# A flamingo block on one core: the chain from the last attention to the first expert product, in another form

## The chip, the cores and the metric

The kernel runs on one core of one Trainium2 chip. The metric is the device time of one execution in microseconds (us); the time before is the median of three runs. A profiled execution of the same kernel gives the trace that is read here.

## The reference

```
x = x + tanh(g_xattn) * xattn(layernorm(x), ctx, bias, mask)     # 2 x 2048 tokens of 512, 16 heads, 77 keys
x = x + tanh(g_ffn)   * ffn(layernorm(x))
ffn(h):                                    # 8 experts of 512 -> 2048 -> 512, top 1, capacity 640
    probs = softmax(h @ gate_w.T + gate_b);  idx = argmax(probs);  top_prob = max(probs)
    pos   = cumsum(one_hot(idx), axis=tokens)[idx] - 1;  keep = pos < capacity
    buf[idx, pos] = h                      # tokens are dispatched to the slots of their expert
    eout  = relu(buf @ w1 + b1) @ w2 + b2
    out   = eout[idx, pos] * top_prob * keep
```

The place of a token depends on the counts of all tokens before it, so the last tokens can be placed only when their gate is known, and an expert can start only when its rows are complete.

## The kernel before

**Phase A** works through 16 groups of 256 tokens (two tiles of 128) as a pipeline: scores and softmax of one group, attention and output projection of the group before, gate, counts and dispatch of the group before that. What is left after the loop is written out in `tail()` of each engine, for the three bodies `last`, `after` and `end`. In them group 14 (the one before the last) and group 15 (the last) are finished.

For a group the chain is: projection on TensorE, residual on VectorE (`residual`, after GpSimd's `base` has added the output bias to the row that SyncE loaded), layer norm (`stats_of_rows` on VectorE, `scale_row` on GpSimd, `normalise2` on ScalarE), eight transposes on TensorE (`h2_t`) with two copies on ScalarE (`h2T_copy`), eight small matmuls for the gate logits (`gate_logits`), six small operations on VectorE (`gate`) that end in the one-hot matrix `oh`, three on GpSimd (`count`, which keeps the running counts in `run`), two matmuls for the cumulative counts (`count_tokens`), two operations on VectorE (`cumulative`), two on GpSimd (`mix`), one on VectorE (the slot number), and last the scatter of the rows by GpSimd into `dispatched_rows` in DRAM (`dispatch`, two indirect DMAs of 128 rows).

A matrix product of phase A or B is done as three products of rounded parts (`three`). So every weight is split into an upper part (a ScalarE copy to the rounded type) and a lower part (a VectorE subtraction, `split1` for W1, `split2` for W2; one quarter of an expert's weight is 128 x 2048). The first two quarters of expert 0 are loaded early, and the tail holds places for their splits.

**Between the phases** SyncE waits for all scatters and stores and for the plan (how many blocks of 128 rows each expert has, made by VectorE from the total counts), raises `phase_b`, and loads the rows of expert 0 (5 blocks, of which as many are used as the plan says; here 4). A block is scaled (`first_rows`), turned by four transposes on TensorE (`first_turn`), and split into `hBT0h` on ScalarE (`first_upper`) and `hBT0l` on VectorE (`first_lower`). Then TensorE does the first four units of the first expert (`first_units`; a unit is 128 hidden columns by all rows: 12 matmuls of 512 columns for 4 blocks).

**Phase B** goes over the experts in quarters: products with W1 (`units`), relu on ScalarE and split on VectorE (`hidden`), products with W2 (`down`).

## Time and profile before

| what | value |
|---|---|
| median of three runs | 1161.72 us (1158.61 to 1162.26) |
| the profiled execution | 1157.66 us, span 1155.9 us |
| TensorE busy | 1088.1 us, 94% of the span |
| VectorE, ScalarE, GpSimd busy | 685.4, 523.9, 319.9 us |
| mean granted TensorE clock | 0.977 of full speed |

The span is the time from the first to the last instruction; the profiled execution's own time is 1.76 us more, and lies 4.06 us under the median of the runs. A granted clock of 1.00 is 2.4 GHz, 0.50 is 1.2 GHz.

### The profile page before, as it was taken

What the parts mean: (1) busy time and instruction counts of PE and PEld (TensorE: products, weight loads), DVE (VectorE), ACT (ScalarE), POOL (GpSimd) and SP (SyncE); (2) the same over time, 40 slices, a digit from 0 to 9 for tenths busy, and PEclk for the clock granted to TensorE, in tenths of its full rate; (3) what the DMA queues carried; (4) which work ended last, traced back from release to release, by engine and by line L of the source; (5) the groups of instructions that cost most, each with busy time, mean ns of one, the idle gap of its engine ahead of it and who ended that gap; (6) DMA issues with size and microseconds to landing.
All of it is one profiled execution on the core that took longest, in us unless ns stands there. A gap on an engine that the chain in (4) does not pass through costs nothing.

```text
span 1155.9 us, 20379 instructions
## 1 busy us (share of the span) xinstructions
PE 1088.1 (94%) x6864; PEld 990.0 (86%) x6864; DVE 685.4 (59%) x1196; ACT 523.9 (45%) x810; POOL 319.9 (28%) x401
## 2 busy tenths in 40 slices
PE   6889999999999999849999999999999999999996
PEld 5689999999999998637888889988989999998885
DVE  4477777777777777634346653356633453335773
ACT  5465555666666655432334543226423322333541
POOL 4335666666666666420001000010000010001000
PEclk9989999999999999959999999999999999999998
DMA  9841222222222211232326552227452224224640
GB/s 335 292 146 56 74 74 74 91 74 73 81 79 76 81 60 46 98 111 101 128 75 211 175 160 71 91 100 246 145 166 74 75 89 155 74 74 176 218 139 17
DMA packets 66316, 135.18 MB, mean 117 GB/s; under 512 B 4011, under 2 KB 4153, under 8 KB 66165
## 3 DMA queue, kind: packets, MB, share of 16 engines
q1 hardware_dynamic: 61269, 120.31, 30.6%
q0 software_dynamic: 4720, 12.83, 2.9%
q8 instruction: 89, 1.46, 0.5%
q14 instruction: 62, 0.51, 0.1%
q10 hardware_dynamic: 176, 0.07, 0.0%
HBM read 101.42 MB, written 34.49 MB: 118 GB/s over the span
## 4 chain that ended last, share of the span: by engine, by line
PE 86%; issue 3%; DVE 3%; ACT 2%; POOL 1%; DMA 1%; ACTq 0%; DVEq 0%; POOLq 0%; SPq 0%
PE sc L1766 12%; PE sc L1768 12%; PE sc L1767 12%; PE acc L1766 12%; PE acc L1768 11%; PE acc L1767 11%; PE tp L1788 4%; PE sc L1813 2%; PE tp L1828 1%; PE tp L1768 1%; PE tp L1767 1%; PE tp L1766 1%; PE tp L1866 1%; PE tp L2040 1%; ACT ctxTh L968 1%
## 5 line engine op out<-in xcount | busy, mean ns | idle before, releaser
L1140 ACT ACTIVATE hid<-sc,b1T 128x320 f32<-128x320 f32 (+2 forms) x169 | 88.2, 524 | 316.6 <-PE sc L1768 240.2
L845 POOL DMA_INDIRECT out_dram<-xr x27 | 27.0, 1000 | 613.2 <-DVE xr L1669 607.6
L1610 DVE CAST hidT1h<-hid 128x256 fp32r<-128x256 f32 (+2 forms) x64 | 24.6, 385 | 141.7 <-ACT hid L1140 136.2
L692 POOL TENSOR_TENSOR s<-s,mx 128x1232 f32<-128x1232 f32 x32 | 72.4, 2263 | 46.9 <-DVE mx L1353 46.8
L701 POOL TENSOR_TENSOR s<-s,rden 128x1232 f32<-128x1232 f32 x32 | 72.1, 2254 | 32.3 <-DVE rden L1402 32.3
L1766 PE MATMUL acc<-xnTl,WqTh 128*128 128x256 f32 x256 | 74.8, 292 | 1.6 <-DVE xnTl L1410 1.6
L1768 PE MATMUL acc<-xnTh,WqTh 128*128 128x256 f32 x256 | 72.3, 283 | 0.0
L1767 PE MATMUL acc<-xnTh,WqTl 128*128 128x256 f32 x256 | 72.3, 282 | 0.0
L1610 DVE CAST hidT0h<-hid 128x256 fp32r<-128x256 f32 (+2 forms) x64 | 24.9, 390 | 78.8 <-ACT hid L1140 78.7
L930 ACT ACTIVATE PT0h<-tp 128x512 fp32r<-128x512 f32 x48 | 28.5, 595 | 83.1 <-PE tp L1788 83.0
L1766 PE MATMUL sc<-hBT0l,W11h 128*128 128x320 f32 (+2 forms) x192 | 61.7, 322 | 1.7 <-ACT hid L1140 1.5
L1788 PE MATMUL tp<-ident,s 128*128 128x128 f32 x384 | 59.0, 278 | 2.9 <-DVE PT0l L1345 2.0
L1767 PE MATMUL sc<-hBT0h,W11l 128*128 128x320 f32 (+2 forms) x192 | 61.1, 318 | 0.0
L1768 PE MATMUL sc<-hBT0h,W11h 128*128 128x320 f32 (+2 forms) x192 | 61.1, 318 | 0.0
L1766 PE MATMUL sc<-hBT0l,W10h 128*128 128x320 f32 (+2 forms) x180 | 58.8, 327 | 2.1 <-DVE hBT0l L1622 2.0
L1767 PE MATMUL sc<-hBT0h,W10l 128*128 128x320 f32 (+2 forms) x180 | 58.1, 323 | 0.0
L1768 PE MATMUL sc<-hBT0h,W10h 128*128 128x320 f32 (+2 forms) x180 | 58.0, 322 | 0.0
L1766 PE MATMUL acc<-WoTl,ctxTh 128*128 128x512 f32 x120 | 48.8, 406 | 7.1 <-DVE ctxTl L1364 5.2
L937 ACT ACTIVATE s<-sc 128x616 f32<-128x616 f32 x64 | 43.7, 684 | 23.6 <-PE sc L1768 23.6
L1766 PE MATMUL acc<-W21l,hidT1h 128*128 128x512 f32 x128 | 50.7, 396 | 3.3 <-DVE hidT1l L1612 1.8
L1788 PEld LDWEIGHTS tp<-ident,s 128*128 128x128 f32 x384 | 46.5, 145 | 5.3 <-issue 4.2
L1766 PE MATMUL acc<-W20l,hidT0h 128*128 128x512 f32 x128 | 50.5, 394 | 0.3 <-issue 0.3
(295 smaller groups left out, 3646.8 us busy)
## 6 DMA issues: line engine op xcount, KB each, us to landing
raw_w<-in_L_ffn_w_dram SPq DMA_DIRECT2D x64, 1024.0 KB, 6.6
dispatched_rows<-row SPq DMA_DIRECT2D x1, 10320.0 KB, 33.8
xr<-dispatched_rows SPq DMA_DIRECT2D x7, 1290.0 KB, 8.4
x_in<-in_x_dram SPq DMA_DIRECT2D x16, 512.0 KB, 4.8
row<-in_x_dram SPq DMA_DIRECT2D x16, 512.0 KB, 3.7
out_dram<-row SPq DMA_DIRECT2D x16, 512.0 KB, 2.8
raw_w<-in_L_xattn_Wkv_w_dram SPq DMA_DIRECT2D x2, 1024.0 KB, 9.1
b2b<-in_L_ffn_b_dram SPq DMA_DIRECT2D x8, 256.0 KB, 4.5
```

The source lines that it names most:

```text
L692: pool.tensor_tensor(st, st, mx[p][:, t, :].unsqueeze(2).to_broadcast([P, HEADS, KEYS]), ALU.subtract).then_inc(s_shifted, 1)
L701: pool.tensor_tensor(st, st, rden[p][:, t, :].unsqueeze(2).to_broadcast([P, HEADS, KEYS]), ALU.mult).then_inc(p_ready, 1)
L845: pool.indirect_dma_start(out_flat, bass.IndirectOffsetOnAxis(ap=xr[odd][:, b, C_TOK:C_TOK + 1].bitcast(I32), axis=0), xr[odd][:, b, 0:D], ...
L930: act.activation(PT[j // 3][0][:, j % 3, :], tp[bank][:, :], ACT.Copy).then_inc(pt_hi, 1)
L937: act.activation(half.rearrange("p (m k) -> p m k", m=2), sc[q][:, :, 0:QK], ACT.Copy).then_inc(scores_ready, 1)
L1140: act.activation(dst, up_out(j, k, h, alone), ACT.Relu, bias=b1T[:, bass.ds(col + j, 1)]).then_inc(hid_made, 2 // parts_of(k))
L1610: dve.tensor_copy(hi, hid_of(j, k)).then_inc(hid_hi, 1)
L1766: pe.matmul(out, cuts_a(a[0]), cuts_b(b[1]), start=first, stop=False, skip_group_check=True)
L1767: pe.matmul(out, cuts_a(a[1]), cuts_b(b[0]), start=False, stop=False, skip_group_check=True)
L1768: return pe.matmul(out, cuts_a(a[0]), cuts_b(b[0]), start=False, stop=last, skip_group_check=True)
L1788: last = pe.transpose(tp[bank][:, a * GTOK + t * P:a * GTOK + (t + 1) * P], s[p1][:, t, col:col + P], ident[:, :])
L1813: pe.matmul(sc[q][:, mm, 0:QK], ones_r[:, :], bias_parts[:, batch, :], start=True, stop=False, skip_group_check=True)
```

## The change

All of it lies between the projections of the last two groups and the first unit of expert 0.

* VectorE: the lower part of the first W1 quarter (`split1(0, 1)`) moves from between the two halves of group 15's attention output to behind group 14's gate. The splits `split1(1, 2)` and `split2(0, 1)`, which stood ahead of the first rows, move behind the first rows and behind the first four units. On ScalarE the upper part of the second W1 quarter moves ahead of the last exponential.
* The counts of group 15 are made without GpSimd: TensorE sums the running counts and the one-hot matrices directly into PSUM (`count_last`), and VectorE does the two additions of `mix` itself (`last_slots`). The totals for the plan come out of the same matmuls.
* TensorE transposes group 15 (`h2_t`) before it counts group 14.
* GpSimd adds the bias to group 15's first row tile before it scales group 14, and prepares the last rows' fields (`fields`) before their slots are known.
* The first rows come in five loads, one for each block. ScalarE scales blocks 0 and 1, VectorE blocks 2 and 3.
* The first unit is done in two halves, which wait for two and for four blocks.
* TensorE does matmuls whose result nobody reads (`keep_busy`): 20 behind the last count, 12 behind `phase_b`, 2 behind each turned block and 4 ahead of the first unit, 44 with four blocks.

```diff
 # GpSimd, tail
                 dispatch()
                 base(1)
+                _, _, _, base_after, count, mix, scale_after, dispatch, *_ = after
+                base_after(0)
                 scale_row()
-                base(0)
-                base(1)
-                scale_row()
+                base_after(1)
+                scale_after()
                 count()
                 mix()
                 dispatch()
-                count()
-                mix()
-                dispatch()
+                *_, fields, send = end
+                fields()
+                send()
 # VectorE, tail
                 ctx_lower(0)
-                split1(0, 1)
                 ctx_lower(1)
...
                 gate()
+                split1(0, 1)
                 cumulative_after()
                 slots_after()
                 gate()
-                cumulative()
-                slots_of_tokens()
+                top()
+                last_slots()
+                def last_slots():
+                    counts = last_sums()[0].rearrange("p (t e) -> p t e", t=GT)
+                    dve.wait_ge(last_counted, 1)
+                    dve.wait_ge(slot_mixed, g2 * 2)
+                    dve.scalar_tensor_tensor(cu[:, :, :], counts, float(CAP), over[:, :, :], ALU.is_gt,
+                                             ALU.mult).then_inc(cum_read, 1)
+                    dve.tensor_tensor(cs[:, :, :], counts, eoff[:, :, :], ALU.add).then_inc(cum_read, 1)
+                    dve.wait_ge(cum_read, g2 * 2 + 2)
+                    dve.tensor_tensor(cv[:, :, :], cs[:, :, :], cu[:, :, :], ALU.add).then_inc(slot_mixed, 1)
+                    dve.wait_ge(slot_mixed, g2 * 2 + 1)
+                    dve.tensor_tensor(cw[:, :, :], cv[:, :, :], oh[:, :, :], ALU.mult).then_inc(slot_mixed, 1)
+                    place()
 # TensorE
+            def keep_busy(times):
+                for _ in range(times):
+                    pe.matmul(sc[1][:, 1, 0:P], ident[:, :], ident[:, :], start=True, stop=True)
+                def count_last(done):
+                    if not done:
+                        pe.wait_ge(route_step, g2 * ROUTE_STEPS)
+                        ones_by(sums_of[:, 0:NE], run[:, :], True, False)
+                        ones_by(sums_of[:, NE:GT * NE], run[:, :], False, False)
+                        ones_by(totals, run[:, :], True, False)
+                        return
+                    pe.wait_ge(gate_step, g2 * GATE_STEPS + GATE_STEPS)
+                    ones_by(sums_of[:, NE:GT * NE], oh[:, 0, :], False, False)
+                    pe.matmul(sums_of, tri[:, :], oh[:, :, :].rearrange("p t e -> p (t e)"), start=False, stop=True,
+                              skip_group_check=True).then_inc(last_counted, 1)
+                    ones_by(totals, oh[:, 0, :], False, False)
+                    ones_by(totals, oh[:, 1, :], False, True).then_inc(count_ready, 1)
 # SyncE
-            sp.dma_start(xr[0][:, 0, :], slot_blocks[:, 0, :]).then_inc(first_block, 16)
-            sp.dma_start(xr[0][:, 1:NB, :], slot_blocks[:, 1:NB, :]).then_inc(xr_loaded[0], 16)
+            for j in range(NB):
+                sp.dma_start(xr[0][:, j, :], slot_blocks[:, j, :]).then_inc(
+                    first_loaded[j] if j < NB - 1 else xr_loaded[0], 16)
```

What stands on TensorE from group 14's gate logits to the first turned block, in the kernel before. `h` is `h2`, the normalised rows; `acc` and `sc` are PSUM banks; `gwT` is the gate's weight.

```order
L1892 MATMUL acc<-gwT,h2T 128x8 x8
L1920 MATMUL acc<-oh,tri 128x16
L1922 MATMUL acc<-pre,ones 128x16
L1828 MATMUL tp<-ident,h 128x128 x8
L1892 MATMUL acc<-gwT,h2T 128x8 x8
L1920 MATMUL acc<-oh,tri 128x16
L1922 MATMUL acc<-pre,ones 128x16
L2030 MATMUL sc<-run,ones 128x8
L485 TENSOR_LOAD plan
L485 ISA x2
L2068 MATMUL acc<-ident,hB 128x128 x4
```

The same place in the changed kernel:

```order
L1939 MATMUL acc<-gwT,h2T 128x8 x8
L1875 MATMUL tp<-ident,h 128x128 x8
L1967 MATMUL acc<-oh,tri 128x16
L1969 MATMUL acc<-pre,ones 128x16
L1976 MATMUL sc<-run,ones 128x8 x3
L1939 MATMUL acc<-gwT,h2T 128x8 x8
L1976 MATMUL sc<-oh,ones 128x8
L1986 MATMUL sc<-oh,tri 128x16
L1976 MATMUL sc<-oh,ones 128x8 x2
L1815 MATMUL sc<-ident 128x128 x20
L1815 MATMUL sc<-ident 128x128 x12
L2132 MATMUL acc<-ident,hB 128x128 x4
```

The transposes of group 15 now stand ahead of group 14's count; three more matmuls stand between that count and group 15's gate logits; 32 matmuls of `ident` by `ident` stand ahead of the first turned block, 20 of them ahead of the load of the plan and 12 behind it.

What stands on VectorE from group 14's one-hot matrix to group 15's slot numbers, in the changed kernel (before, `W10l` stood 17 rows ahead of `oh`, and `cv` and `cw` were GpSimd's):

```order
L1404 TENSOR_TENSOR oh<-wr,wm 128x16
L1338 TENSOR_TENSOR W10l<-raw_w_0,W10h 128x2048
L1465 SCALAR_TENSOR_TENSOR cu<-acc,over 128x16
L1467 TENSOR_TENSOR cs<-acc,eoff 128x16
...
L1404 TENSOR_TENSOR oh<-wr,wm 128x16
L1475 TENSOR_REDUCE exs<-ex 128x2
L1477 RECIPROCAL exr<-exs 128x2
L1499 SCALAR_TENSOR_TENSOR cu<-sc,over 128x16
L1501 TENSOR_TENSOR cs<-sc,eoff 128x16
L1503 TENSOR_TENSOR cv<-cs,cu 128x16
L1505 TENSOR_TENSOR cw<-cv,oh 128x16
L1487 TENSOR_REDUCE slot<-cw 128x2
```

The split of the first W1 quarter now follows group 14's `oh` at once, and group 15 goes from its count to its slots on VectorE alone.

What stands on VectorE from the plan to the first unit, in the changed kernel (before, `W11l` and `W20l` stood between the load of the plan and the first `hBT0l`):

```order
L490 TENSOR_LOAD plan
L490 ISA x2
L1666 COMPARE_AND_BRANCH
L1658 TENSOR_SCALAR hid<-xr 128x512
L1658 TENSOR_SCALAR spare<-xr 128x512
L1666 UNCONDITIONAL_BRANCH
L1663 TENSOR_TENSOR hBT0l<-acc,hBT0h 128x4x128 x2
L1671 COMPARE_AND_BRANCH
L1663 TENSOR_TENSOR hBT0l<-sc,hBT0h 128x4x128 x2
```

Blocks 2 and 3 (`hid` and `spare` hold them scaled) are scaled here, and no weight is split before the rows are done.

## Rows read from the trace of the kernel before

**Rows 1.** The page: busy us, share of the span, instructions, by engine

```profile
PE 1088.1 (94%) x6864; PEld 990.0 (86%) x6864; DVE 685.4 (59%) x1196; ACT 523.9 (45%) x810; POOL 319.9 (28%) x401
```

**Rows 2.** The chain of waits, 485 to 560 us: start, us, what

```profile
497.10 3.57 PE acc L1892 x16
...
510.72 0.34 SPq L606
511.11 5.27 DMA xr<-dispatched_rows
```

**Rows 3.** TensorE in order of time: start, us, instruction, idle before and releaser

```profile
481.71 0.50 PE L1766 MATMUL sc<-WoTl,qTh 128*128 128x512 f32 x1 [1.09 <-DVE qTl L1364]
...
487.29 1.03 PE L1828 MATMUL tp<-ident,h 128*128 128x128 f32 x8
...
526.52 0.40 PE L1766 MATMUL sc<-hBT0l,W10h 128*128 128x512 f32 x1
...
540.52 0.40 PE L1766 MATMUL acc<-W20l,hidT0h 128*128 128x512 f32 x1
```

**Rows 4.** VectorE in order of time, and one row of all W10l splits

```profile
463.58 1.97 DVE L1382 TENSOR_TENSOR lm<-lg,lmx 128x16 f32<-128x16 f32 x1
...
477.41 3.45 DVE L1326 TENSOR_TENSOR W10l<-raw_w,W10h 128x2048 fp32r<-128x2048 f32 x1
...
492.15 0.17 DVE L1392 TENSOR_TENSOR oh<-wr,wm 128x16 f32<-128x16 f32 x1
...
501.73 0.17 DVE L1392 TENSOR_TENSOR oh<-wr,wm 128x16 f32<-128x16 f32 x1
...
536.39 0.69 DVE L1612 TENSOR_TENSOR hidT0l<-hid,hidT0h 128x512 fp32r<-128x512 f32 x1
...
L1326 DVE TENSOR_TENSOR W10l<-raw_w,W10h x16: 2291/2293/3453, 477.4 to 1111.1; 128x2048 fp32r<-128x2048 f32 x16
```

**Rows 5.** GpSimd in order of time

```profile
461.06 4.46 POOL L701 TENSOR_TENSOR s<-s,rden 128x1232 f32<-128x1232 f32 x2 [2.75 <-DVE rden L1402]
...
477.40 1.31 POOL L717 TENSOR_TENSOR row<-row,tgbo 128x512 f32<-128x512 f32 x1
...
483.64 0.73 POOL L658 TENSOR_TENSOR row<-ve,mhalf 128x2 f32<-128x2 f32 x1 [4.93 <-DVE ve L1247]
...
484.83 0.24 POOL L663 TENSOR_SCALAR row<-nm 128x2 f32<-128x2 f32 x1 [0.19 <-POOL nm L660]
...
492.52 0.19 POOL L728 COPY pre<-run 128x8 f32<-128x8 f32 x1 [1.23 <-DVE oh L1392]
...
493.17 0.20 POOL L731 TENSOR_TENSOR run<-pre,oh 128x8 f32<-128x8 f32 x1
...
506.53 1.08 POOL L768 DMA_INDIRECT dispatched_rows<-row,slot  x1 [0.92 <-POOL tokf L761]
```

**Rows 6.** SyncE's last row load; us to landing by the page; landing of the first block, L606

```profile
479.06 0.37 SPq L549 DMA_DIRECT2D row<-in_x_dram  x1
...
raw_w<-in_L_ffn_w_dram SPq DMA_DIRECT2D x64, 1024.0 KB, 6.6
...
row<-in_x_dram SPq DMA_DIRECT2D x16, 512.0 KB, 3.7
...
DMA to landing us min/median/max: 2.7/2.7/2.7
```

**Rows 7.** Stretches: length, busy PE, PEld, DVE, ACT, POOL, granted clock, DMA share, GB/s

```profile
61.30:64.70 3.40, 3.32 (x16) 3.23 (x16) 2.23 (x11) 1.56 (x8) 0.00 (x0) 0.50 0.00 0
64.70:68.10 3.40, 3.40 (x16) 3.37 (x16) 0.74 (x2) 1.60 (x3) 0.00 (x0) 0.51 0.55 166
...
522.00:525.40 3.40, 3.31 (x8) 2.64 (x9) 0.00 (x0) 0.00 (x0) 0.00 (x0) 0.50 1.05 404
```

**Rows 8.** Plain matmuls of set-up: weight loads at half clock, matmuls at full clock

```profile
61.47 2.21 PEld L1742 LDWEIGHTS sc<-h,s 77*128 77x128 f32 x10 [0.30 <-DVE WoTl L1295]
...
15.91 4.45 PE L1726 MATMUL sc<-h2T,s 128*128 128x154 f32 x32
```

More of the change, by code:

```diff
@@ L378, in flamingo_block @@
         count_ready = sem("count_ready")
-        first_block = sem("first_block")
+        last_counted = sem("last_counted")
+        first_loaded = [sem(f"first_loaded{i}") for i in range(NB - 1)]
         xr_loaded = [sem(f"xr_loaded{i}") for i in range(2)]
@@ L425, in wait_attended, with last_sums @@
             return attended(I, q)
+        def last_sums():
+            return sc[0][:, 1, 0:GT * NE], sc[0][:, 0, 0:NE]
         def ctx_of(I):
@@ L747, in scale_row, with fields @@
                     norm_scale(g1, mv2, ve2, row[p1][:, :, C_RSTD], nm2, row[p1][:, :, C_NMR], var2, scaled2)
-                def dispatch():
+                def fields():
                     if not has(I, -2):
@@ L761, in dispatch, with send @@
                     pool.tensor_scalar(tokf[:, :], tokf[:, :], float(GTOK), None, ALU.add).then_inc(row_ready, 1)
+                def send():
+                    if not has(I, -2):
+                        return
+                    g2, p2 = num(I, -2), par(I, -2)
                     pool.wait_ge(row_ready, g2 * 3 + 3)
@@ L789, in tail @@
             def tail(last, after, end):
-                shift, divide, _, base, count, mix, scale_row, dispatch = last
+                shift, divide, _, base, count, mix, scale_row, dispatch, *_ = last
                 shift(0)
@@ L807, in tail @@
                 dispatch()
-                _, _, _, _, count, mix, _, dispatch = end
-                count()
-                mix()
-                dispatch()
+                *_, fields, send = end
+                fields()
+                send()
             def keys_lower(m):
@@ L1160, in _ @@
             first_rows(0)
+            first_rows(1)
             first_upper(0)
-            first_rows(1)
-            with act.If(n0 > 2):
-                first_rows(3)
             first_upper(1)
@@ L1465, in slots_of_tokens, with place @@
                     dve.reciprocal(exr[:, :], exs[:, :]).then_inc(top_ready, 1)
+                def place():
+                    if not has(I, -2):
+                        return
+                    g2 = num(I, -2)
                     dve.wait_ge(slot_mixed, g2 * 2 + 2)
@@ L1505, in tail @@
             def tail(last, after, end):
-                pt_lower, row_max, ctx_lower, gate, sums, _, _, residual, cumulative, slots_of_tokens, stats_of_rows = last
+                pt_lower, row_max, ctx_lower, gate, sums, _, _, residual, cumulative, slots_of_tokens, stats_of_rows, _, _ = last
                 pt_lower(0)
@@ L1519, in tail @@
                 gate()
-                pt_lower_after, _, ctx_lower, gate, _, _, _, residual_after, cumulative_after, slots_after, stats_after = after
+                pt_lower_after, _, ctx_lower, gate, _, _, _, residual_after, cumulative_after, slots_after, stats_after, _, _ = after
                 for j in range(3):
@@ L1537, in tail @@
                 gate()
+                split1(0, 1)
                 cumulative_after()
                 slots_after()
-                _, _, _, gate, _, _, _, _, cumulative, slots_of_tokens, _ = end
+                _, _, _, gate, *_, top, last_slots = end
                 gate()
-                cumulative()
-                slots_of_tokens()
+                top()
+                last_slots()
             def head(before, start):
@@ L2026, in _ @@
             tail(*tail_bodies(stages))
-            pe.wait_ge(route_step, GROUPS * ROUTE_STEPS)
-            pe.matmul(sc[0][:, 0, 0:NE], ones[:, :], run[:, :], start=True, stop=True).then_inc(count_ready, 1)
+            keep_busy(20)
             pe.wait_ge(phase_b, 1)
+            n0 = blocks_of(pe, 0)
+            keep_busy(12)
             def prepare(first, j):
@@ L2069, in first_turn @@
                 last.then_inc(hBT_full, 1)
+                keep_busy(2)
             for_blocks(pe, n0, first_turn)
+            keep_busy(4)
             pe.wait_ge(w1_ready, 1)
-            pe.wait_ge(hBT_ready, n0)
             def first_units(k):
-                for j in range(UNITS):
+                for h, (lo, hi, blocks) in enumerate({2: [(0, 2 * P, 2)], 4: [(0, 2 * P, 2), (2 * P, 4 * P, 4)],
+                                                      5: [(0, CAP // 2, 3), (CAP // 2, CAP, 5)]}[k]):
+                    pe.wait_ge(hBT_ready, blocks)
+                    out = up[:, h, 0:CAP // 2] if k == NB else up[:, 0, lo:hi]
+                    for c in range(DC):
+                        last = three(out, W1[0], hBT[0], lambda z: z[:, c, 0:P], lambda z: z[:, c, lo:hi],
+                                     c == 0, c == DC - 1)
+                    if k == NB or hi == k * P:
+                        last.then_inc(up_full, 2 // parts_of(k))
+                for j in range(1, UNITS):
                     unit(0, 0, 0, j, k, False)
```

73 lines of the change are left out of this document (43 added, 30 removed).

## The prediction

> **What bounds the kernel now.** I read the page first: TensorE is busy for 94% of the span [rows 1], so time can only be won where it waits. The busy tenths by slice put the one long hole between the phases, and there I read the chain of waits [rows 2]: group 15's gate logits end at 497.10 + 3.57 = 500.67, the first row load is issued at 510.72, and the rows are there at 516.4. Then I read the engines in order of time. TensorE's first unit ends at 526.52, where the second begins, and from there to 540.52 it does 60 matmuls of 512 columns in 14.0 us, 0.233 each, without a wait [rows 3]. So whatever moves the end of the first unit moves the end of the kernel by as much, if nothing later becomes late. I cut the chain in four: to the end of group 15's gate logits (500.67), to the first scatter (506.53, [rows 5]: 5.86 us), to the first row load (510.72: 4.19 us), and to the end of the first unit (526.52: 15.80 us).
>
> **To the gate logits of group 15.** The split out of the projections ends a wait of 1.09 us on TensorE [rows 3], where the second half of the attention output stood behind a split of 3.45 us [rows 4]. Little of that arrives. GpSimd now adds the bias to group 15's first rows before it scales group 14. These rows are loaded from 479.06 on and take 3.7 us [rows 6], to 482.76; the addition takes 1.3, as at 477.40, and the scaling 1.43 (483.64 to 485.07) [rows 5], so it ends at 485.5, 0.4 later than before. ScalarE's 1.5 us behind it let the transposes start at about 487.1, against 487.29 [rows 3]. Group 14's gate is at most 0.15 earlier; its one-hot matrix, ready before at 492.32 [rows 4], is ready at about 492.15.
>
> Now the split stands right behind it: 2.29 us [rows 4], 492.1 to 494.4. Group 14's three small count operations on GpSimd would start about 0.2 after the matrix, and take 0.85 together (492.52 to 493.37 before, [rows 5]). Do the two run side by side? The rows say no. The subtraction `lm` at 463.58 takes 1.97 us where it takes 0.17 elsewhere, and ends as GpSimd's 4.46 us of softmax division end (465.52) [rows 4, 5]. The split at 477.41 takes 3.45 instead of 2.29, and the bias addition on GpSimd began at 477.40 for 1.31 [rows 4, 5]: VectorE lost 1.16 us, about what was left of it. These rows show VectorE waiting for a GpSimd operation that began first; none shows the reverse. Bounds for GpSimd's wait are thus 0 and 2.0 us. I take 2.0, since the two never overlapped and here the split comes first. (The Trainium skill, page "SBUF — State Buffer", section "SBUF: two separate sides", states it in both directions: a VectorE operation with two SBUF inputs and a GpSimd operation that reads SBUF share a port pair that whoever starts first holds for its whole length. By that rule the count is held and the sum is the -4.3 below; by the direction alone that the rows show it would be -6.1.)
>
> So the counts end at about 495.35, and TensorE counts group 14 at 495.5. An eight-column product costs 3.57 / 8 = 0.45 us here, at half clock [rows 2]: two for the count (to 496.4), three new ones for the running sums (to 497.7), eight gate logits (3.57, to 501.3). The transposes of group 15 lie ahead, inside the wait. **Term 1: 501.3 against 500.67, +0.6.** On VectorE, group 14's cumulative sum is queued behind the split, but needs the count at 496.4, after the split's end. SyncE's third load of W1 waits for the split too, and the last rows' store behind it: issued at about 495, with 6.6 us for a megabyte and 3.7 for half of one [rows 6] one after the other, it is over by 505.3, before the scatter.
>
> **To the first scatter.** Six operations on VectorE give the matrix, 1.23 us (500.67 to 501.90, [rows 2, 4]). Before, 4.63 us followed to the scatter: GpSimd, TensorE, VectorE, GpSimd, VectorE, and three field operations on GpSimd. Now TensorE follows (0.15 to start, two products of 0.45, some 0.15 to the end: 1.2), then five VectorE operations with steps of 0.2 (0.9), then the scatter 0.92 behind its last condition [rows 5]: 4.25 in all. The fields lie beside it. **Term 2: 4.25 against 5.86, -1.6.** The scatter starts at 505.5. From there the way to the first load stays (4.19 us; the plan's five operations end earlier), so that load is issued at 509.7, 1.0 earlier.
>
> **To the end of the first unit.** Two things run side by side. The rows: one block landed in 2.7 us [rows 6], four together 5.7 us after the first issue [rows 2]; single loads are then some (5.7 - 2.7) / 4 = 0.75 apart, and the fourth lands at 514.65. Scaled, turned and split, it would let the second half of the unit start at about 517.1 and end at 518.6. The dummies: TensorE begins the first of 44 at 504.4, behind four more products. Each shows as two records, as the gate's eight products show as sixteen. At half clock a weight load of this size takes 0.22 (2.21 / 10), at full clock a record of 154 columns 0.139 (4.45 / 32) [rows 8], of 128 columns an estimated 0.12: 0.44 and 0.24 us a dummy. The clock stands at half in this stretch. It rose after 3.4 us of unbroken matmuls from 522.0 on, and after 6.8 from 61.3 on [rows 7]. I take 5 us, to 509.4: 11 dummies at half clock, 21 at full, so that the 32 ahead of the first block end at 514.4, after its data. Then four blocks of four transposes (0.13 each, 1.03 for eight, [rows 3]) with two dummies each make 4.0 us, four dummies 1.0, and the unit's 24 half-size matmuls 2.8 (0.117 each): 522.2. The dummies thus set the pace, and hand back some 3.6 us of what the rows won; they give a unit at full clock in return, where before two thirds of it ran at half [rows 7]. **Term 3: 522.2 - 509.7 = 12.5 against 15.8, -3.3.** Each us by which the clock rises later costs 0.45.
>
> The splits behind: `W11l` falls under the first unit. `W20l` now follows the fourth unit's split, which ended at 536.39 + 0.69 = 537.08, and is needed at 540.52 [rows 3, 4]: 3.44 us for 2.29, so it costs nothing, with 1.15 to spare; without that cover it would cost up to 2.3. The `W11h` copy on ScalarE lies under the gate logits.
>
> **Sum.** 0.6 - 1.6 - 3.3 = -4.3 us. The profiled execution's own time is 1157.66 (span 1155.9, and 1.76 around it), which becomes 1153.4; the median of the runs is 4.06 above it, so I predict **1157.4** there.
>
> **Rivals.**
> *GpSimd is not held by the split.* For: no row shows it held. Against: above. Then TensorE counts as soon as its transposes are done, about 493.7 instead of 495.5, and all that follows is 1.8 earlier: -6.1, 1155.6.
> *The dummies do not raise the clock (the other side).* The mechanism is the 32 matmuls ahead of the first block, in TensorE's own order. For: TensorE was busy from 61.3 to 64.7 with plain matmuls of this kind, and the clock stayed at 0.50 until 68 [rows 7]; the gate logits from 497.10, back to back for 3.57, did not raise it either [rows 2]. Against: the dummies go on unbroken for longer than either stretch. At 0.44 each the 32 end at 518.5, the four blocks (1.04 + 0.88 each) at 526.2, the last dummies at 528, the unit at some 533 against 526.5: +6.5, 1168.2. It decides from where the clock is still at half some 14 us after the first dummy, about 518; by then 9 us at 0.45 have used up the 4.3.
> *The gain is only part of it:* the clock rises late in the bounds, the plan or a landing holds the first load, or `W20l` comes late. Each takes 1 to 3 us: 1158.5 to 1161.
>
> **How the numbers follow.** My forecast has a chance of 0.42, GpSimd not held 0.22, no rise 0.20, the partial gain 0.16. The range has to reach the first two with their spread (dummies that cost nothing would give -7.9, 1153.8) and the partial gains, and part of the way to the fourth: 1153.2 to 1164. Some 0.15 lies above it and 0.05 below. This measurement can tell about 0.3%, 3.5 us, from no change. Of the forecast about 0.65 exceeds that, of the first rival nearly all, of the rest almost nothing: faster 0.50, slower 0.18 (nearly all of the no-rise case), the same 0.32.
>
> **What would show it.** In the changed profile: GpSimd's `pre` either takes about 2 us or starts at 494.4 (term 1), or at 492.4 with `W10l` stretched; the first scatter is 4.2 us behind the last gate logit; the granted clock is 1.00 when the first block is turned; TensorE has no wait between the dummies and the first unit, and blocks are split before it asks for them. I would be wrong if the clock falls or stays low there, if the dummies cost other than 0.24 and 0.44, or if a wait for `W20l` stands at the first product with W2.

## The result, and the profile after

The changed kernel takes 1155.95 us (median of 11 runs, 1153.55 to 1157.14); the kernel before, run beside it, 1161.2 us (11 runs, 1157.62 to 1163.98). The ratio is 0.9954 with a 95% interval of 0.9938 to 0.997, so it is faster by about 5.3 us. The prediction was 1157.4 us and a gain of 4.3. A second set of five runs had a median of 1155.17 us, beside 1161.21 for the kernel before; the ratio on record, 0.9954, is the same for both sets. Ratios are of fast runs alone: one run of a later kernel (1245.5 us) and one of the kernel before beside it (1235.37), at a granted clock of 0.83 and 0.84, are left out.

The profiled execution took 1155.95 us with a span of 1154.1. Its work ahead of the change ran 2 us later than in the profile before, so I count times from a point that lies ahead of everything that was changed: the start of group 13's first scatter on GpSimd. First of the kernel before, then of the changed one:

```profile
475.03 1.08 POOL L768 DMA_INDIRECT dispatched_rows<-row,slot  x1 [0.91 <-POOL tokf L761]
```

```profile
477.12 1.08 POOL L782 DMA_INDIRECT dispatched_rows<-row,slot  x1 [0.91 <-POOL tokf L770]
```

The page of the changed kernel answers [rows 1], and its chain of waits (start, us, what) answers [rows 2]. The 10 us wait for rows is gone from the chain; the dummies (L1815) stand in its place:

```profile
PE 1102.0 (95%) x6972; PEld 1005.1 (87%) x6972; DVE 684.7 (59%) x1199; ACT 523.4 (45%) x809; POOL 320.0 (28%) x396
```

```profile
494.64 2.06 POOL pre L737
...
498.30 1.27 PE sc L1976 x6
499.56 3.43 PE acc L1939 x16
...
506.15 9.43 PE sc L1815 x64
515.58 0.44 PE acc L2132 x4
```

TensorE, VectorE, GpSimd and SyncE of the changed kernel in order of time (start, us, instruction, idle before and what ended it), against [rows 3 to 6]:

```profile
497.29 0.58 PE L1967 MATMUL acc<-oh,tri 128*128 128x16 f32 x2 [1.17 <-POOL run L740]
...
499.42 3.56 PE L1939 MATMUL acc<-gwT,h2T 128*128 128x8 f32 x16
504.28 0.59 PE L1976 MATMUL sc<-oh,ones 128*128 128x8 f32 x2 [1.30 <-DVE oh L1404]
...
506.00 9.58 PE L1815 MATMUL sc<-ident 128*128 128x128 f32 x64
515.42 0.60 PE L2132 MATMUL acc<-ident,hB 128*128 128x128 f32 x4
...
518.50 1.50 PE L1815 MATMUL sc<-ident 128*128 128x128 f32 x12
519.76 0.36 PE L1808 MATMUL sc<-hBT0l,W10h 128*128 128x256 f32 x1
```

```profile
494.27 0.17 DVE L1404 TENSOR_TENSOR oh<-wr,wm 128x16 f32<-128x16 f32 x1
494.36 2.29 DVE L1338 TENSOR_TENSOR W10l<-raw_w,W10h 128x2048 fp32r<-128x2048 f32 x1
...
533.14 2.28 DVE L1345 TENSOR_TENSOR W20l<-raw_w,W20h 128x2048 fp32r<-128x2048 f32 x1
```

```profile
485.06 1.29 POOL L726 TENSOR_TENSOR row<-row,tgbo 128x512 f32<-128x512 f32 x1 [4.27 <-DMA row<-in_x_dram]
...
494.64 2.06 POOL L737 COPY pre<-run 128x8 f32<-128x8 f32 x1 [2.09 <-DVE oh L1404]
...
507.10 1.07 POOL L782 DMA_INDIRECT dispatched_rows<-row,slot  x1 [1.54 <-DVE slot L1487]
```

```profile
511.28 2.24 SPq L612 DMA_DIRECT2D xr<-dispatched_rows  x5
```

And stretches of 2 us under the dummies (columns as in [rows 7]; the granted clock is the number behind the five engines):

```profile
508.00:510.00 2.00, 2.00 (x12) 2.00 (x11) 0.00 (x0) 0.00 (x0) 1.15 (x2) 0.50 0.17 61
510.00:512.00 2.00, 2.00 (x17) 2.00 (x17) 0.00 (x0) 0.00 (x0) 0.00 (x0) 0.85 0.17 65
512.00:514.00 2.00, 2.00 (x21) 2.00 (x20) 0.00 (x0) 0.05 (x1) 0.00 (x0) 1.00 0.86 255
```

By the four steps of the prediction, in us (the last column is a second profile of the same kernel; the first unit ends at 522.67, where the first product of 512 columns starts):

| step | before | predicted | changed | again |
|---|---|---|---|---|
| group 13's first scatter to group 15's last gate logit | 25.64 | 26.2 | 25.86 | 25.80 |
| to group 15's first scatter | 5.86 | 4.25 | 4.12 | 4.13 |
| to the first row load | 4.19 | 4.19 | 4.18 | 4.17 |
| to the end of the first unit | 15.80 | 12.5 | 11.39 | 12.35 |
| together | 51.49 | 47.2 | 45.55 | 46.45 |

The chain is shorter by 5.9 and 5.0 us, more than the 4.3 predicted. But behind it, in phase B, the profile of the changed kernel loses some of that against the profile of the kernel before. From GpSimd's first scatter of the first expert's results (611.15) to that of the second's (674.23) the changed kernel takes 63.1 us, the kernel before 58.3 (615.00 to 673.29). Behind that the changed kernel is 2.7 us quicker (472.1 against 474.8 to the last scatter), so 2.1 us are lost on balance. In the stretch of the loss TensorE stands still in the middle of a unit:

```profile
654.27 0.30 PE L1809 MATMUL tp<-hBT0h,W10l 128*128 128x320 f32 x1
657.76 0.64 PE L1810 MATMUL tp<-hBT0h,W10h 128*128 128x320 f32 x1 [3.19 <-issue]
```

Nothing that the profile shows released it ("issue"), and the matmul behind it takes 0.64 instead of 0.30: the granted clock fell too (0.50 from 657.8 to 660). In the DMA view of the stall alone (654.3 to 657.8), one packet on the instruction queue stands beside the weight loads (the page has 90 such packets with 1.47 MB, 16 KB each):

```profile
q1 hardware_dynamic: 548, 1.09, 99.3%
q8 instruction: 1, 0.02, 1.8%
```

Waits of TensorE without a releaser are in the kernel before as well. The lists of waits (engine, line, releaser: us in all, times, longest us), first of the kernel before, then of the changed one:

```profile
PE tp L2040 <- issue: 3.4, 3, 1.5
```

```profile
PE tp L1810 <- issue: 3.2, 1, 3.2
PE tp L2106 <- issue: 2.6, 2, 1.9
```

L2040 and L2106 are the same transposes, of a later expert's rows; in TensorE's program they stand right behind a test of the number of blocks. So 3.4 us of such stalls became 5.8, and the one in the middle of a unit is new.

So there were two kinds of question: which part of the change made the chain shorter, and what this stall is.

### The profile page after: what moved, and what is told of

Same layout as the page of the kernel before. It is cut to its first block, busy times and chain, and to the rows that moved or that the text cites. A ratio compares the mean times of both kernels' runs of the same rounds, so it can differ in the third digit from the quotient of the medians.

```text
span 1154.1 us, 20592 instructions
## 1 busy us (share of the span) xinstructions
PE 1102.0 (95%) x6972; PEld 1005.1 (87%) x6972; DVE 684.7 (59%) x1199; ACT 523.4 (45%) x809; POOL 320.0 (28%) x396
## 3 DMA queue, kind: packets, MB, share of 16 engines
q8 instruction: 90, 1.47, 0.5%
## 4 chain that ended last, share of the span: by engine, by line
PE 84%; issue 4%; DVE 3%; ACT 2%; DMA 2%; POOL 1%; ACTq 0%; DVEq 0%; POOLq 0%; SPq 0%
PE sc L1808 12%; PE sc L1809 12%; PE sc L1810 12%; PE acc L1808 12%; PE acc L1810 11%; PE acc L1809 11%; PE tp L1835 4%; PE sc L1860 2%; PE tp L1875 1%; PE tp L1810 1%; PE tp L1808 1%; PE tp L1809 1%; PE tp L1913 1%; PE sc L1815 1%; ACT ctxTh L985 1%
## 5 line engine op out<-in xcount | busy, mean ns | idle before, releaser
L1809 PE MATMUL sc<-hBT0h,W10l 128*128 128x320 f32 (+2 forms) x184 | 58.3, 317 | 0.0
L1810 PE MATMUL sc<-hBT0h,W10h 128*128 128x320 f32 (+2 forms) x184 | 58.3, 317 | 0.0
L1808 PEld LDWEIGHTS acc<-xnTl,WqTh 128*128 128x128 f32 x256 | 48.9, 191 | 2.0 <-DVE xnTl L1422 1.8
```

What stands on the lines that cost most here:

```text
L1808: pe.matmul(out, cuts_a(a[0]), cuts_b(b[1]), start=first, stop=False, skip_group_check=True)
L1809: pe.matmul(out, cuts_a(a[1]), cuts_b(b[0]), start=False, stop=False, skip_group_check=True)
L1810: return pe.matmul(out, cuts_a(a[0]), cuts_b(b[0]), start=False, stop=last, skip_group_check=True)
```

## The experiments

One table for all; the columns are the start of group 15's first scatter and the end of the first unit, from group 13's first scatter; the stretch from the first row load to the end of the first unit; from the first expert's first scatter of results to the second's; and the ratio to the kernel before, with its interval.

| kernel | scatter | first unit | load to unit | expert 1 to 2 | ratio |
|---|---|---|---|---|---|
| before | 31.50 | 51.49 | 15.80 | 58.3 | 1 |
| changed | 29.98 | 45.55 | 11.39 | 63.1 | 0.9954 [0.9938, 0.9970] |
| changed, again | 29.93 | 46.45 | 12.35 | 64.0 | 0.9954 [0.9938, 0.9970] |
| split back | 28.97 | 44.81 | 11.66 | 63.5 | 0.9934 [0.9910, 0.9958] |
| no dummies | 29.79 | 44.37 | 10.39 | 55.4 | 0.9956 [0.9936, 0.9975] |
| two loads | 31.03 | 51.31 | 16.11 | 63.5 | 0.9970 [0.9947, 0.9993] |
| lean dummies | 31.01 | 47.89 | 12.70 | 56.6 | 0.9927 [0.9899, 0.9955] |
| lean, shifted | 31.62 | 46.80 | 11.00 | 63.5 | 0.9991 [0.9967, 1.0016] |
| one piece | 30.39 | 46.83 | 12.26 | 61.4 | 0.9943 [0.9923, 0.9963] |
| split back, no dummies | 28.96 | 43.58 | 10.43 | 55.6 | 0.9943 [0.9926, 0.9959] |
| the same, shifted by 32 | 29.20 | 43.92 | 10.54 | 56.5 | 0.9923 [0.9903, 0.9942] |
| the same, shifted by 16 | 29.09 | 43.35 | 10.07 | 55.4 | 0.9928 [0.9902, 0.9955] |
| unshifted, early products behind | 27.95 | 42.84 | 10.70 | 55.4 | 0.9938 [0.9916, 0.9959] |
| all of these, shifted by 16 | 28.36 | 42.91 | 10.37 | 55.6 | 0.9902 [0.9875, 0.9929] |

**The split back between the projections.**

```diff
                 ctx_lower(0)
+                split1(0, 1)
                 ctx_lower(1)
...
                 gate()
-                split1(0, 1)
                 cumulative_after()
```

> The split of W1 (W10l) goes back between the two halves of group 15's attention output on VectorE; all else as in the changed kernel. Times are counted from the start of group 13's first scatter. Theory (GpSimd's count of group 14 is held by the split that runs ahead of it): GpSimd's pre takes about 0.2 us instead of 2.06, TensorE counts as soon as its transposes of group 15 are done, and the gate logits of group 15 end at about 24.5 us instead of 25.86, the first unit at 44.1 instead of 45.55; the kernel is about 1.4 us faster than the changed one. Rival (the place of the split is neutral: what GpSimd gains, TensorE's projections lose again, by the wait of 1.09 us that stood there before): gate logits at 25.7 to 26.1, first unit at 45.3 to 45.8, same time as the changed kernel.

GpSimd's copy takes a tenth of its 2.06 us when no split runs ahead of it:

```profile
494.48 0.19 POOL L737 COPY pre<-run 128x8 f32<-128x8 f32 x1 [1.72 <-DVE oh L1404]
```

```profile
483.51 0.50 PE L1808 MATMUL sc<-WoTl,qTh 128*128 128x512 f32 x1 [1.11 <-DVE qTl L1376]
...
494.36 1.97 PE L1875 MATMUL tp<-ident,h 128*128 128x128 f32 x8 [1.32 <-ACT h L1003]
496.12 0.45 PE L1967 MATMUL acc<-oh,tri 128*128 128x16 f32 x2
```

TensorE now counts (L1967) right behind its transposes. The gate logits end at 24.85 us, a gain of 1.0, not 1.4: the old wait (1.11 us on TensorE) is back and makes the transposes 0.5 later (17.54 behind group 13's first scatter, 17.04 in the changed kernel). Both theories are in this number; the held GpSimd is the larger part.

**No dummies.** The calls `keep_busy(20)`, `(12)`, `(2)` and `(4)` are removed.

> All 44 dummy matmuls are left out; all else as in the changed kernel. Theory (the dummies give back in the first units more than they cost): the rows are turned as they land and the first unit's data are ready 2 to 3 us sooner, but at the clock's lower level, so that the first unit ends at 45 to 47.5 us from group 13's first scatter (45.55 with the dummies) and the fourth unit at 54.5 to 56.5 (53.94 with them); the kernel is 0.5 to 2.5 us slower than the changed one. Rival (the dummies cost more than they give): the first unit ends by 43.5, the fourth by 52.5, and the kernel is 1.5 us or more faster.

The first unit ends at 44.37, earlier than with the dummies and earlier than the theory had it. The blocks are turned at half clock as they land, and the clock rises in the meantime:

```profile
517.56 1.12 PE L2130 MATMUL acc<-ident,hB 128*128 128x128 f32 x4 [8.69 <-ACT hB L1165]
...
520.60 0.81 PE L2130 MATMUL sc<-ident,spare 128*128 128x128 f32 x4
521.58 0.38 PE L1808 MATMUL sc<-hBT0l,W10h 128*128 128x256 f32 x1 [0.16 <-DVE hBT0l L1663]
521.80 0.28 PE L1809 MATMUL sc<-hBT0h,W10l 128*128 128x256 f32 x1
```

```profile
518.00:520.00 2.00, 1.84 (x10) 1.40 (x9) 0.77 (x2) 1.21 (x3) 0.00 (x0) 0.50 0.64 245
520.00:522.00 2.00, 1.84 (x11) 1.60 (x10) 1.96 (x4) 1.32 (x3) 0.00 (x0) 0.75 0.04 8
522.00:524.00 2.00, 2.00 (x20) 2.00 (x19) 2.00 (x3) 0.13 (x1) 0.00 (x0) 1.00 0.00 0
```

The half-size matmuls of the unit take 0.11 us from start to start, as with dummies. My theory falls: the clock rose during the turning itself, which single loads, about 1 us apart, keep almost unbroken (the gaps here are 0.16 us). All six kernels without dummies need 10.1 to 10.7 us from the load to the end of the unit, all with the full set 11.4 to 12.4 (two loads aside). The rival's size (1.5 us or more) is not reached: about 1 to 1.5 us. In the time of this kernel the gain doesn't show (0.9956 against 0.9954).

**Two loads instead of five.**

```diff
-            for j in range(NB):
-                sp.dma_start(xr[0][:, j, :], slot_blocks[:, j, :]).then_inc(
-                    first_loaded[j] if j < NB - 1 else xr_loaded[0], 16)
+            sp.dma_start(xr[0][:, 0, :], slot_blocks[:, 0, :]).then_inc(first_loaded[0], 16)
+            sp.dma_start(xr[0][:, 1:NB, :], slot_blocks[:, 1:NB, :]).then_inc(xr_loaded[0], 16)
...
```

The lines not shown make ScalarE and VectorE wait for the second load instead of the single ones.

> The first rows are loaded as before, the first block in one load and the other four in a second; dummies, halves and order of the changed kernel stay. Theory (the single loads matter, since the dummies end at about the time at which the third and fourth block are there): blocks 1 to 3 come at about 5.5 us behind the first issue, are scaled and turned later, and the first unit ends 1 to 2.5 us later than in the changed kernel (12.4 to 13.9 us behind the first load instead of 11.39). Rival (the dummies alone set the pace and there is slack for the rows): the first unit ends within 0.4 us of the changed kernel's, and so does the kernel.

```profile
511.53 0.61 PE L2130 MATMUL acc<-ident,hB 128*128 128x128 f32 x4
...
516.10 1.11 PE L2130 MATMUL acc<-ident,hid 128*128 128x128 f32 x4 [3.51 <-ACT hid L1163]
```

TensorE waits 3.51 us for the second block, the clock falls in that wait (the next block takes 1.11 instead of 0.61), and the load to the end of the unit takes 16.11 us, 15.80 before the change. That is more than the theory's bound of 13.9. Without the single loads nothing of the last step's gain is left, and the dummies' clock is lost in the gap.

**Lean dummies.** Only the 20 and 12 ahead of the first block stay.

> The two dummies behind each turned block and the four ahead of the first unit are left out, the 32 ahead of the first block stay. Theory (behind the clock's rise these twelve cost 0.22 us each and give nothing, since the clock stays up over the short gaps): the first unit ends 1.5 to 2.6 us sooner, at 43 to 44 us from group 13's first scatter instead of 45.55, the fourth at 51.4 to 52.4, and the kernel is about 2 us faster than the changed one. Rival (the rows set the pace there, or the clock falls in the gaps): the first unit ends at 45 or later, the fourth at 53.4 or later, and nothing is gained.

```profile
516.79 0.58 PE L1808 MATMUL sc<-hBT0l,W10h 128*128 128x256 f32 x1 [0.54 <-DVE hBT0l L1663]
517.17 0.41 PE L1809 MATMUL sc<-hBT0h,W10l 128*128 128x256 f32 x1
...
529.47 0.39 PE L1808 MATMUL sc<-hBT0l,W11h 128*128 128x512 f32 x1
532.64 0.40 PE L1809 MATMUL sc<-hBT0h,W11l 128*128 128x512 f32 x1 [2.78 <-issue]
```

In this profile the rival is right: TensorE waits for rows between the blocks, the granted clock falls to half as the unit begins, and the unit ends at 47.89. But the kernel had the best ratio of this group (its interval touches the others'), which the chain doesn't explain. The stall of 3.2 us is not at its old place; one of 2.78 us stands in the fifth unit of the first expert (the expectations call it the sixth), and from the first expert to the second it takes 56.6 us instead of 63.1. What may bear on that is that TensorE's program has 56 instructions fewer ahead of this code; the next runs test it.

**The changed kernel again.**

> The changed kernel once more, unaltered, for the 3.2 us in which TensorE stands at 654 us in the middle of a unit with no wait that the profile shows. Theory (TensorE's own program is fetched late there, at a place that the program's layout fixes): the same stall of about 3 us at the same matmul (first of a product of the second expert's W2-side or W1-side work, 176 to 178 us behind group 13's first scatter), and about 63 us from the first expert's stores to the second's, where the kernel before takes 58. Rival (chance): no stall there, 57 to 59 us, and the kernel 4 to 5 us faster in that profile.

```profile
657.16 0.41 PE L1810 MATMUL tp<-hBT0h,W10h 128*128 128x320 f32 x1 [2.68 <-issue]
```

The same matmul, 2.68 us, and 64.0 us from expert to expert: not chance. The kernels with the split back and with two loads, whose TensorE programs are as long, stall at this matmul too (3.11 and 2.98 us).

**The program shifted.** Products of 12 by 12 at the start of TensorE's program, where it waits 7 us for the first weights. They leave every later instruction as it is, only further on in the program.

```diff
             pe.wait_ge(consts_made, 2)
+            for _ in range(14):          # 14, 32 or 16
+                pe.matmul(sc[1][0:12, 1, 0:12], ident[0:12, 0:12], ident[0:12, 0:12], start=True, stop=True)
```

> As the kernel without the twelve late dummies (fourteen in the program, 56 instructions), and 14 products of 12 by 12 put at the very start of TensorE's program, where it waits 7 us for the first weights: they do nothing for the result and shift all the code behind them back to where it lies in the changed kernel. Theory (where TensorE runs out of program is set by the layout): the stall of 2.8 us in the sixth unit of the first expert, which that kernel showed, is gone, and a stall of about 3 us stands where the changed kernel has it, 63 us from the first expert's stores to the second's instead of 56.6. Rival (chance, or the data): stalls as in the kernel without the twelve dummies, 56 to 58 us there.

```profile
659.01 0.31 PE L1812 MATMUL tp<-hBT0h,W10h 128*128 128x320 f32 x1 [2.77 <-issue]
```

The lean kernel, shifted back to where the code lies in the changed one, stalls at the changed kernel's matmul (2.77 us), no longer in the fifth unit, and needs 63.5 us from expert to expert. Its runs spread more than any other's, and the longer ones have the lower mean granted clock (1152.21 us at 0.981, 1167.3 us at 0.969), so its ratio is poor; why they spread is open. Its clock stayed up through gaps of 1.22 and 0.54 us and the unit ended 11.00 us behind the load, so the fall in the lean kernel was one outcome, not the rule.

**Split back and no dummies, and the same shifted by 32 and by 16.**

> The two experiments together that shortened the chain: the split of W1 back between the halves of group 15's attention output, and no dummies at all. Theory (the gains add): from group 13's first scatter the gate logits of group 15 end at 24.6 to 25.0 us, the first row load is issued at 33.0 to 33.4, the first unit ends at 43.3 to 44.0 (45.55 in the changed kernel) and the first product with W2 starts at 57.4 to 58.0 (59.54); the kernel is 1.5 to 2 us faster than the changed one, a ratio to the kernel before of 0.992 to 0.994. Rival (without the dummies the clock's rise falls by chance at another point of the first unit): the first unit ends at 44.5 to 46.5, and nothing is gained over the changed kernel.

> As the kernel with the split back and no dummies, and 32 products of 12 by 12 at the very start of TensorE's program (128 instructions), so that all code behind lies where it lay in the kernel without the twelve late dummies. Theory (layout sets the stalls): in the first expert's sixth unit TensorE stands for about 2.8 us, as there, and from the first expert's stores to the second's it takes 56 to 58 us without a stall over 2 us; the rest of the chain is as without the shift. Rival (chance, or another cause): no stall in the sixth unit; the first product with W2 starts 57.4 to 58.0 us behind group 13's first scatter.

> As the kernel with the split back and no dummies, with 16 products of 12 by 12 at the very start of TensorE's program (64 instructions; the run before had 32 and 128). Theory (the layout of TensorE's program sets where it stalls): the stalls without a releaser lie elsewhere than with no shift (five of 0.5 to 2.1 us, all behind 700 us) and than with 32 (one of 3.7 us in the sixth unit of the first expert), and they sum to another time, anything from 1 to 6 us; the chain to the first product with W2 starts 57.4 to 58.2 us behind group 13's first scatter if none falls into it. Rival (the stalls belong to places of the program's flow): they stand at the same matmuls as with no shift.

The gains of the chain add: 28.96 to 29.20 for the scatter, 43.35 to 43.92 for the first unit, 7.6 to 8.1 less than before. The stalls move with the shift. With 32 (where the code lies as in the lean kernel):

```profile
531.36 0.40 PE L1811 MATMUL sc<-hBT0h,W11l 128*128 128x512 f32 x1
535.48 0.50 PE L1812 MATMUL sc<-hBT0h,W11h 128*128 128x512 f32 x1 [3.72 <-issue]
```

one stall of 3.72 us in the fifth unit, one matmul away from the lean kernel's (and 1.1 us at the transposes, 1.3 in the lean kernel). Unshifted, five stalls behind 700 us sum to 5.4 us, the longest of 2.1; with 16, two sum to 2.3 us, 55.4 us from expert to expert, and the profiled execution takes 1146.08 us, the lowest of seven runs with a median of 1151.0. The list of waits of that kernel (engine, line, releaser: us in all, times, longest):

```profile
PE tp L2106 <- issue: 2.3, 2, 1.4
```

So the stalls in the middle of a unit go with the place of the code in TensorE's program: with 14 and with 32 products they came out where the theory had them, within one matmul. With 16 theory and rival are each half right. Three of the five unshifted stalls are gone; the two that are left stand at the transposes at which two stood unshifted, between the same products (1.39 us for 2.11, one transpose earlier, and 0.88 for 1.00). What decides at which transposes TensorE stalls, in the kernel before too, the runs don't show.

**The early products behind the gate logits.**

```diff
-                count_last(False)
                 gate_last()
+                count_last(False)
                 count_last(True)
```

> As the kernel with the split back and no dummies, and the three products of the running sums with ones, which lie ahead of group 15's gate logits on TensorE, stand behind them. Theory (these three, 1.28 us at half clock, lie on the path that the prediction's first term counts, while TensorE waits 1.30 us behind the gate logits for the one-hot matrix): from group 13's first scatter the gate logits of group 15 end at 23.6 to 23.9 us instead of 24.84, the scatter starts at 27.7 to 28.1 instead of 28.96, the first product with W2 at 56.4 to 56.8 instead of 57.57, about 1.1 us off the time. Rival (something else bounds the gate logits, or the products now delay those behind the one-hot matrix): scatter at 28.7 or later, no gain.

```profile
500.77 3.56 PE L1939 MATMUL acc<-gwT,h2T 128*128 128x8 f32 x16
504.18 1.43 PE L1976 MATMUL sc<-run,ones 128*128 128x8 f32 x6
505.63 0.60 PE L1976 MATMUL sc<-oh,ones 128*128 128x8 f32 x2
```

The three products of the running sums fill the 1.30 us in which TensorE waited for the one-hot matrix. The scatter starts 1.01 us earlier than in the kernel it was made from (27.95 against 28.96), as expected; the first unit gains 0.74, since the clock rose only within it: its first five matmuls take 0.21 us or more from start to start, the others 0.12. The time doesn't show the gain (0.9938 against 0.9943).

**All of it together, and the first unit in one piece.**

> The edits that shortened the chain together, in the layout with the fewest stalls so far: split back between the halves of group 15's attention output, no dummies, the three early products behind the gate logits, and 16 products of 12 by 12 at the very start of TensorE's program. Theory (chain gains and layout add): from group 13's first scatter the scatter of group 15 starts at 27.7 to 28.3 us, the first product with W2 at 56.3 to 57.4, no stall of TensorE without a releaser of more than 1.5 us behind it, and a ratio to the kernel before of 0.989 to 0.9925, the best of all. Rival (the scatter of the runs comes from the clock's grid and not from the layout): the chain as said, but stalls elsewhere and a ratio of 0.993 to 0.995, as with the same edits unshifted.

1148.14 us (1146.06 to 1152.52), ratio 0.9902: the best kernel, about 6 us faster than the changed one by the ratios, though its interval touches those of its parts. The chain is as expected but for the scatter (28.36, 0.06 over the bound), and one stall is longer than I gave it (2.1 us).

```diff
-                4: [(0, 2 * P, 2), (2 * P, 4 * P, 4)]
+                4: [(0, 4 * P, 4)]
```

> The changed kernel with its first unit in one piece of 512 columns, as before the change, where it waits for all four blocks; all else, the dummies too, stays. Theory (the dummies hold TensorE until almost all four blocks are split, so that the halves are worth little here): the first unit ends at 45.7 to 46.1 us from group 13's first scatter instead of 45.55 (46.45 in the second profile), the kernel within 0.5 us of the changed one but for stalls of another layout. Rival (the halves carry part of the gain): the first unit ends at 46.6 or later.

```profile
517.22 1.50 PE L1815 MATMUL sc<-ident 128*128 128x128 f32 x12
519.11 0.50 PE L1808 MATMUL sc<-hBT0l,W10h 128*128 128x512 f32 x1 [0.39 <-DVE hBT0l L1663]
```

46.83, by the bound I set the rival's side. But its gate logits were 0.4 to 0.5 us later, ahead of the edit, and 12.26 us from the load lies between the 11.39 and 12.35 of the changed kernel's two profiles. What the row shows is a wait of 0.39 us for the last split behind the dummies; halves could have used no more than that. This test is inconclusive within 0.5 us, and the ratio doesn't tell either.

## Why the prediction was right, and where it was off

**Term 1, to the gate logits: +0.2 instead of +0.6.** The mechanism was right, and it rested on a reading that no row showed in this direction: GpSimd's copy takes 2.06 us behind the split and 0.19 without it. The Trainium skill (page "SBUF — State Buffer", section "SBUF: two separate sides") has the pair held by whoever starts first, in both directions; the trace agrees. The first rival (GpSimd not held) is refuted by that row. The bias addition did wait for its row load (485.06, behind 4.27 us of idle time), as worked out. The three early products that I added at 1.3 us are on the path; the experiment that puts them behind the gate logits takes 1.0 us of them off it.

**Term 2, to the scatter: -1.74 instead of -1.6.** The rows have each step within 0.15 us of the sum: TensorE's count 1.30 us behind the gate logits, the scatter 1.54 us behind GpSimd's last field, 0.9 behind the slot numbers. No run puts GpSimd's count back, so this term is read from the profile alone.

**Term 3, to the end of the first unit: -4.4 and -3.5 instead of -3.3.** The dummies did set the pace in the first profile: no wait stands between them and the unit. The sizes were near: 9.4 us for the 32 (10.0 predicted), the clock up 4.6 us behind the first (5 taken; 0.85 in the stretch from 510 puts the rise at 510.6), a block with its two dummies 0.88 (1.0 taken). In the second profile the rows came late once (0.89 us). The second rival (dummies don't raise the clock) is out: 1.00 from 512 on.

The step of the prediction that failed is its account of what the dummies are for: "they give a unit at full clock in return". Without them the unit ran at full clock as well in five of six kernels, and but for its first five matmuls in the sixth, and the step was about 1 us shorter. What differs from before is that TensorE turned four blocks with gaps of 0.24 us at most, where it had waited 1.9 us between blocks and 2.0 us ahead of the unit; where a gap was left, with two loads, the clock fell in spite of the dummies. The 3.6 us that the dummies were to "hand back" were also too many: without them the step took 10.1 to 10.7 us, where the rows were to allow 8.9. That estimate let only the second half of the unit follow the last block; but TensorE turns all four blocks before it starts the first half, so that in the kernel without dummies the whole unit, 2.8 us, lies behind (521.58 to 524.40). The halves thus save little. What it is worth that the two weight splits no longer stand ahead of the rows, no run tests.

**The splits behind** cost nothing, as said: `W20l` ends at 535.42, the first product with W2 starts at 536.66, 1.24 us later (1.15 predicted).

**The total** came out near by cancelling, and that was luck. The prediction took the profiled execution from 1157.66 to 1153.4 us and added 4.06 for the median. The profiled execution took 1155.95: the chain gained 1.6 us more than the sum, but the work ahead of it began 2.1 us later, and from the first product with W2 to the start of the last scatter, 1146.3, the changed kernel takes 609.7 us and the kernel before 607.6 (to 1148.1), 2.1 us lost (4.1 in the second profile). No term held either. The 4.06 us, which nothing explained, became 0: this profiled run is the median. The prediction shifted all of phase B as one block ("so whatever moves the end of the first unit moves the end of the kernel by as much, if nothing later becomes late"); in the profile TensorE's stalls became longer, 5.8 us for 3.4. Whether a typical run loses this too is open: the profile of the kernel before is 3.5 us faster than the median of its 11 runs, and the medians differ by 5.3, as much as the chain alone gained. But the kernel with two loads, whose chain is only 0.2 us shorter than before the change, is faster by its runs as well (0.9970 [0.9947, 0.9993]), so a median isn't the chain alone. From the end of the first unit to the last scatter the profiles take 618.4 us (shift by 16) to 625.6 (the second of the changed kernel; 621.6 before): what lies behind the chain varies by as much as the chain gained.

The experiments show that the stall in the middle of a unit goes with the place of the code; that it is a late fetch of the program is the reading of it, not shown. For it: in each of three such stalls (654.3 to 657.8 in the changed kernel, 529.8 to 532.7 in the lean one, 531.7 to 535.6 with the shift by 32) exactly one 16 KB packet of the instruction queue lies in the stall, as in those of the second profile and of the lean kernel shifted. Busy DMA engines are not needed for it: the other queue takes 99.3% of them in the first, 17.0% in the second. Against it: the view doesn't say whose program a packet holds, and at the transposes the packet starts ahead of the stall (between 628.2 and 628.4 for a stall from 629.2 to 631.1 in the changed kernel). The Trainium skill (page "Runtime: NRT & Kernel Launch", section "Instruction fetch mechanics") has an engine's program fetched in blocks of 16 KiB ahead of its use, and calls the cost mostly hidden. The block size agrees with the packets here; if the reading is right, the cost isn't hidden in these three, with 2.8 to 3.7 us each. The same section has a taken branch to a block that isn't held wait for its fetch. Phase B branches on the number of blocks, and the transposes with the other stalls stand right behind such a test; but these three lie between two matmuls of one unit, where no branch is taken. Whether a branch shortly ahead made the next block late, no run here shows.

Still open: the profiled executions of one kernel differ by 2 us in the work ahead of the change (477.12 and 474.9 for the changed kernel), and runs of one kernel by 2 to 15 us, mostly the longer the lower their mean granted clock (kernel before: 1156.79 us at 0.977, 1165.77 us at 0.970). A profile gives one execution: the first three steps of the chain agree within 0.1 us in two profiles, the last differs by 1.0, and the total is known to no better than 2 or 3.

## What to carry to other kernels

Read a change from a fixed point just ahead of it and step by step, and then read what lies behind it as well: added instructions can cost more than their own time, or less, when they move the code that follows. Before buying a faster clock with idle matmuls, feed the real work without gaps (one load for each block) and look at whether the clock rises by itself. A small GpSimd operation on the path should not start behind a long VectorE operation with both inputs in SBUF; a small matmul that is ready early belongs into a wait, not ahead of the work that the wait is for.

## What the runs showed of the hardware

* A VectorE subtraction of 2.29 us with both inputs in SBUF held a GpSimd copy of 128 x 8 that started 0.28 us behind it until its end: 2.06 us instead of 0.19.
* TensorE stood up to 3.7 us in the middle of a unit without a releaser; the stalls of 2.7 to 3.7 us stood at a place that 56 and 128 instructions ahead of it in the program moved; stalls of 0.4 to 2.5 us stood at transposes behind a test of the block count, in the kernel before too. With 64 instructions all stalls without a releaser sum to 2.3 us, without them to 5.4.
* A product of 128 x 128 by 128 columns in fp32 took 0.44 us at half clock and 0.22 at full (the estimate was 0.44 and 0.24).
* The clock rose during the transposes of the first blocks (begun at 517.56 in the kernel without dummies, risen between 520 and 522), as it did under the dummies (begun at 506.00, risen between 510 and 512).
